# Third stage of a two-layer graph network: one residual a step on VectorE, and a new order of small matmuls on TensorE

## What was changed

On VectorE, the two residuals that stood together at the end of steps 5, 7 and 9 are spread: one in each of the steps 5 to 10. Steps 11, 13 and 14 keep theirs. On TensorE, in even steps, `second_layer` and `flip` are issued ahead of `to_slots`, which stood ahead of both.

```diff
--- before.py
+++ after.py
@@ -1943,7 +1943,7 @@
                     scores(s + 1, 0, CT)
                 if s == NT + 1:
                     normalise(0)
-                done = GROUPS[(s - 5) // 2] if s % 2 and s >= 5 else GROUPS[-1] if s == NT + 3 else ()
+                done = {NT: (6, 7), NT + 2: (8, 9), NT + 3: (10,)}.get(s, (s - 5,) if 5 <= s < NT else ())
                 for t in done:
                     residual(t)
                 if s == NT:
@@ -2080,12 +2080,12 @@
                     fourth_layer(LG)
                 else:
                     g = (s - 4) // 2
-                    if s < NT:
-                        to_slots(s + 1)
                     if g >= 0:
                         second_layer(g)
                     if 2 <= s < NT + 2:
                         flip(s - 2)
+                    if s < NT:
+                        to_slots(s + 1)
                     if g >= 0:
                         third_layer(g)
                     if s < NT:
```

## The program it belongs to

```python
Wh = jnp.einsum('nf,hfd->hnd', x, W)
e = jax.nn.leaky_relu(e_src[:, :, None] + e_dst[:, None, :], ALPHA)
e = jnp.where(adj[None] > 0, e, NEG)
att = jax.nn.softmax(e, axis=-1)
h = jax.nn.elu(jnp.einsum('hnm,hmd->hnd', att, Wh))
enc = jnp.transpose(h, (1, 0, 2)).reshape(x.shape[0], -1)
out = jax.nn.relu(enc @ W1.T + b1)      # 512 -> 256
out = jax.nn.relu(out @ W2.T + b2)      # 256 -> 128
out = jax.nn.relu(out @ W3.T + b3)      # 128 -> 256
out = out @ W4.T + b4                   # 256 -> 512
x = _layernorm(x + out)
```

## Baseline

| | |
|---|---|
| device time, median of 3 | 377.9 us (374.76 to 378.87) |
| profiled execution | 378.02 us, span 374.4 us |
| mean granted clock of TensorE | 0.929 |
| TensorE busy, whole span | 312.1 us (83%) |
| VectorE busy | 269.5 us (72%) |
| GpSimd busy | 200.9 us (54%) |
| ScalarE busy | 168.2 us (45%) |
| 270 to 285 us: TensorE, VectorE, GpSimd busy | 15.00, 9.89, 12.26 us of 15 |
| 285 to 300 us | 12.57, 13.78, 11.95 us of 15 |
| 300 to 315 us | 15.00, 13.18, 11.12 us of 15 |
| 330 to 345 us | 14.87, 9.59, 0.00 us of 15 |

### One profiled run, no edit

The page is one execution under the profiler, slowest core; times in us unless marked ns, Lnnn a source line. Parts: engine busy times, 40 slices in busy tenths (PEclk is TensorE's granted clock), DMA queues, the critical chain, the costliest instruction groups (busy, mean ns, idle before and its releaser), DMA issues. The chain is left out here.

```text
span 374.4 us, 5377 instructions
## 1 busy us (share of the span) xinstructions
PE 312.1 (83%) x1827; PEld 194.1 (52%) x1836; DVE 269.5 (72%) x653; ACT 168.2 (45%) x366; POOL 200.9 (54%) x168
## 2 busy tenths in 40 slices
PE   1899699999999989879969466498898899999860
PEld 1345455556546458765657243245554565565620
DVE  7969886787889767244778474778766989885851
ACT  1777636877777765411251430242333415236311
POOL 5478788887878830040001487888887886200210
PEclk9999879999999999898979858599999999999995
DMA  7920392345443212353000277565666656401052
GB/s 269 320 109 3 120 351 89 143 133 130 161 131 99 88 44 61 114 141 147 29 31 24 45 182 210 135 191 177 175 202 175 181 164 162 126 5 39 5 226 77
DMA packets 27146, 48.79 MB, mean 130 GB/s; under 512 B 10479, under 2 KB 11524, under 8 KB 27114
## 3 DMA queue, kind: packets, MB, share of 16 engines
q1 hardware_dynamic: 17188, 26.58, 22.4%
q0 software_dynamic: 8192, 18.96, 18.7%
q10 hardware_dynamic: 1734, 2.86, 2.1%
HBM read 37.08 MB, written 11.71 MB: 130 GB/s over the span
## 5 line engine op out<-in xcount | busy, mean ns | idle before, releaser
L426 POOL DMA_INDIRECT got<-in_adj,eidx x79 | 97.3, 1231 | 30.6 <-issue 23.8
L1689 POOL DMA_INDIRECT g_G<-node_records,nbr x64 | 88.0, 1375 | 21.5 <-issue 19.4
L2001 PE MATMUL Zg<-g_G,g_slots 128*128 128x512 f32 x128 | 59.9, 619 | 6.1 <-DVE g_G L1846 6.1
L2001 PEld LDWEIGHTS Zg<-g_G,g_slots 128*128 128x128 f32 x128 | 25.3, 200 | 34.0 <-issue 30.5
L1846 DVE TENSOR_TENSOR g_G<-g_G,g_wgt 128x3072 f32<-128x3072 f32 (+2 forms) x12 | 36.0, 2997 | 0.6 <-ACT g_wgt L1745 0.6
L1731 ACT ACTIVATE g_o<-MPg,bias 128x256 f32<-128x256 f32 (+1 forms) x28 | 12.7, 458 | 39.3 <-PE MPg L1966 39.3
L699 PE MATMUL FY<-xmid,near 128*128 128x512 bf16 x99 | 25.1, 406 | 0.0
L1700 POOL TENSOR_TENSOR stat<-stat,g_half 128x8 f32<-128x8 f32 (+2 forms) x3 | 3.2, 1080 | 40.5 <-DVE stat L1870 40.5
L709 PE MATMUL FY<-nodes,natural 128*128 128x512 f32 x44 | 22.0, 637 | 2.1 <-ACT natural L472 1.4
L699 PE MATMUL FY<-xlo,near 128*128 128x512 bf16 x99 | 22.8, 379 | 0.0
L699 PE MATMUL FY<-mlpn,near 128*128 128x512 bf16 x90 | 21.2, 379 | 1.8 <-ACT ybuf L513 1.4
(11 more groups left out here) (344 smaller groups left out, 641.6 us busy)
## 6 DMA issues: line engine op xcount, KB each, us to landing
adjt<-in_adj SPq DMA_DIRECT2D x10, 677.0 KB, 5.0
node_records<-recb SPq DMA_DIRECT2D x10, 264.0 KB, 2.9
adj_x_rows<-ybuf ACTq DMA_DIRECT2D x10, 256.0 KB, 3.5
x_rows<-nodes SPq DMA_DIRECT2D x10, 256.0 KB
g_x<-x_rows SPq DMA_DIRECT2D x10, 256.0 KB, 3.6
nodes<-in_x SPq DMA_DIRECT2D x2, 1024.0 KB, 8.2
out<-g_x SPq DMA_DIRECT2D x1, 2048.0 KB
got<-in_adj,eidx POOLq DMA_INDIRECT x79
```

The source lines that it names most:

```text
L426: nc.gpsimd.indirect_dma_start(out=got[:, e:e + 1], out_offset=None, in_=adj.rearrange("a (b k) -> (a b) k", k=1), in_offset=bass.Indirect ...
L1689: nc.gpsimd.indirect_dma_start(out=G[t % 3][:, c, :], out_offset=None, in_=v["rec_dram"], in_offset=bass.IndirectOffsetOnAxis(ap=nbr[:, t, ...
L2001: last = nc.tensor.matmul(Z[:, t % 2, :], slots[t % 2][:, c, :], G[t % 3][:, c, 0:D], start=(c == 0), stop=(c == chunks(t) - 1))
```

## Forecast, written ahead of the run

Gathers were taken to set the pace until about 285 us, TensorE's chain from 291 to 358 us. Gains of 1.67 us (step 6) and 0.72 us (steps 8 and 10) sum to 2.4 us: 375.5 us, range 372.9 to 378.4 us.

## Timing with the edit

Change in run time: -1.3%.

| | before | after |
|---|---|---|
| device time, median of 19 runs each | 376.71 us (373.35 to 381.5) | 373.45 us (369.13 to 378.32) |
| ratio | | 0.9874, 95% interval 0.984 to 0.9907 |
| profiled execution, span | 378.02 us, 374.4 us | 375.44 us, 370.6 us |
| mean granted clock of TensorE | 0.929 | 0.923 |
| TensorE busy, 285 to 345 us | 57.31 us of 60 | 59.20 us of 60 |

The kernel became faster by 1.3%, 4.7 us by the ratio (3.5 to 6.0 us), where 2.4 us were forecast. The ratio is taken over the fast runs alone (12 of the 19 of the kernel after), while the medians are those of all runs, and they differ by 3.26 us. The median of 373.45 us lies inside the range, 2.05 us under the 375.5 us of the likeliest case; 1.2 us of this is the kernel before itself, whose median is 376.71 us over 19 runs against the 377.9 us over 3 from which the forecast started.

What follows compares the result with a forecast made beforehand.

Steps and rivals of the forecast that it cites:

- likeliest case: Whole kernel: step 6 gains 1.67 us, steps 8 and 10 together 0.72 us, giving 375.5 us.
- The gathers set the pace ahead of step 6: Until about 285 us VectorE's scores wait for their gather DMA; the change feeds no gathers, so this part stays.
- Step 6 gains 1.67 us: Step 6: without the second residual ahead of the product, the aggregation starts at about 293.2 in place of 294.88 us.
- Steps 8 and 10 gain 0.36 us each: TensorE, steps 8 and 10: denominators and source scores fill the weight load's wait for the relu, 0.72 us in both.
- The moved residual falls where the product has over a microsecond of slack: VectorE, steps 8 and 10: its product isn't last there, so the moved residual fits in over a microsecond of slack.
- The way to the other side: From step 6 VectorE sets the pace: 1.67 us given back, steps 8 and 10 lose about 1.05 us each: 380.0 us.
- That the time most likely stays within 1% (0.70): Whole kernel's time: within 1% has chance 0.70, faster by over 1% 0.24, slower by over 1% 0.06.

## Looking back

### Why the prediction was right on the mechanism and too small on the size

**What makes the kernel faster.** In step 6 of the pipeline (the step in which TensorE aggregates tile 6) the big product of VectorE starts 3.90 us after the scores of the tile in place of 5.79 us, because one residual is gone from between them, and TensorE does the second layer and the transpose in the 2.31 us in which it waited for VectorE. In steps 8 and 10 the denominators and source scores fill TensorE's wait of 0.36 us for a relu. From the scores of tile 6 to the start of the last aggregation the kernel before took 53.22 and 53.05 us in two traces, and the changed kernel 50.35, 50.36 and (with the old order in steps 2 and 4) 50.35 us. The difference of 2.7 to 2.9 us is passed on to the end: from the last aggregation to ScalarE's last operation it is 26.6 us in both kernels. With VectorE's part alone (ratio 0.9936, 0.9899 to 0.9973) 1.88 us of it are there, with TensorE's part alone (ratio 0.9973, 0.9932 to 1.0014) 0.96 us, and 1.88 + 0.96 = 2.84 us is the whole within 0.03 us.

**The gathers set the pace ahead of step 6, so nothing moves there: right.** There the scores of tiles 2 to 6 wait 1.5 to 3.3 us for their gather in every trace. The change of order in steps 2 and 4 alone gave a ratio of 1.0015 (0.9969 to 1.006). From the scores of tile 1 to those of tile 6 it is 51.5 to 52.2 us in all eight traces, in no order that follows the change.

**Step 6 gains 1.67 us: mechanism right, term too small, 2.18 us were measured.** This is the step of the forecast that failed. The sum had 1.67 us for step 6 and 0.72 us for steps 8 and 10, together 2.4 us, where the trace has 2.87 us; the term was too small in two places. The forecast took the 0.35 us between the end of the product (294.53 us) and the aggregation (294.88 us) for a delay that always stands behind a product. It was TensorE's own lateness: where the product ends last, the aggregation starts 0.06 us behind it. That is 0.29 us. The other 0.22 us came with VectorE's small operations: from scores to product it took 1.89 us less, where the residual that left takes 1.67 us. The second trace of the kernel before shows 5.59 us there in place of 5.79 us, so 0.2 us of this belongs to the one trace that the forecast read, and against the second trace step 6 gains 9.29 - 7.32 = 1.97 us.

**Steps 8 and 10 gain 0.36 us each, by filling TensorE's wait for the relu: right.** It was 0.40 us each. In the chain of waits the relu's 0.48 us is gone from both.

**The moved residual falls where the product has over a microsecond of slack: right.** In the changed kernel the product ends 2.9, 0.5, 3.3 and 1.3 us ahead of the aggregation of tiles 7 to 10, and the moved residuals stand in front of the products of tiles 7 and 9, and behind that of tile 10. The 0.5 us of tile 8 is a place where none was added (1.16 us in the kernel before), and its scores wait 1.16 us for their gather. This is likely the next thing to bind, which no run tested.

**The way to the other side (380.0 us, VectorE setting the pace and the later source scores costing about a microsecond a step) didn't happen.** With TensorE's part alone, the one with this cost and no relief on VectorE, the stretch still became 0.96 us shorter.

**That the time most likely stays within 1% (0.70): wrong, the measured change was 1.3%.** The mis-sized term doesn't explain this by itself, since the traces' 2.9 us are 0.8%. The comparison of 19 runs each gave 4.7 us (3.5 to 6.0 us). A second comparison of the same two kernels gave 0.9947, 2.0 us (0.9 to 3.1 us). The two ratios don't count all runs; the medians of all of them differ by 3.3 us in the first comparison (373.45 against 376.71 us) and by 3.5 us in the second (371.9 against 375.37 us), so by the medians the two agree, within 0.8 us of the traces' 2.7 to 2.9 us. But two medians of the unchanged kernel, 378.25 and 375.37 us, differ by 2.9 us too, so the times alone can't size the gain. The spans of the first pair of traces differ by 3.8 us: 0.6 us lies ahead of the scores of tile 6, 2.9 us in the stretch that the change touches, and 0.35 us behind ScalarE's last operation. What the first ratio has beyond 2.9 us wasn't found in any stretch that the change touches, and its cause stays open. Two causes of scatter were seen that don't hang on the change and are as large: the scores of tile 6 start anywhere from 280.35 to 285.44 us from one trace to the next, and the granted clock of TensorE can fall inside step 6 (1.3 us in one trace). Whether one of them fell unevenly on the two kernels in the first comparison isn't known. The range of 372.9 to 378.4 us holds the median of 373.45 us because it is 5.5 us wide, and not because the size was right. A tempting story, that the kernel before loses time to such a fall more often because TensorE waits longer in its step 6, isn't shown: both its traces have the granted clock at 1.00 there.

### What to carry to other kernels

Two engines that wait for each other are to be costed as a meeting of two ends, each computed from its own work: the gap that a trace shows in front of the meeting belongs to the later one, and it vanishes when the other becomes the last. Work that nobody waits for soon (a residual, statistics) belongs behind the operations that release another engine, and independent small matmuls belong in the wait between two dependent layers; both are worth only what the step's last wait shows, here 1.9 and 1.0 us of 376. Where single executions scatter by 1%, distances inside the trace from a common event, equal to 0.01 us in three traces of the changed order and to 0.17 us in two of the kernel before, can tell a gain of 0.3% that the times alone can't.

### What the runs showed of the hardware

A fall of TensorE's clock isn't decided by the wait in front of it alone. In the kernel with the new order in steps 2 and 4 only, TensorE waited 1.53 us, and the granted clock was 0.50 from 291 to 294 us; four matmuls of the second layer then took 2.05 us in place of 1.11 us. In the first trace of the kernel before the wait was 2.31 us, and the clock stayed at 1.00.

GpSimd's issue of a gather that starts during VectorE's product ends only behind the product. Between the products an issue takes 1.00 us, but the one at 289.16 us in the kernel after takes 3.77 us and ends at 292.93 us, 0.88 us behind the product (288.70 to 292.05 us). The same stands at the products of tiles 1 to 8 in this trace: such an issue takes 3.4 to 4.1 us and ends 0.87 or 0.88 us behind the product, which itself takes 3.35 us each time. So a product costs the gathers about 2.8 us, and by an estimate from these rows a tile's six gathers take 10.6 us (six times 1.3 us and this); the scores of tiles 2 to 6 lie 10.5 to 10.7 us apart, which is the pace of the stage ahead of step 6. The Trainium skill, page "SBUF — State Buffer", section "SBUF: two separate sides", says that VectorE and GpSimd share a pair of ports, and that a VectorE operation with two SBUF inputs, as the product has, and a GpSimd operation that reads SBUF lock each other out of it: the one that starts first holds it for the whole instruction. The trace agrees in the wait of 3.77 us; that the ports are its cause no run here shows.
